# The instruction lists of all engines of a two-layer vision tower, laid out anew

**Profile.** One profiled execution on the slowest core, in us unless ns is written; L12 is line 12 of the kernel. 1 busy time (PEld: TensorE's weight loads), 2 busy tenths in 40 slices (PEclk: granted clock), 3 DMA queues, 4 the chain that ended last, 5 costly groups with the idle time before them and its releaser, 6 DMA issues. The chain is left out here.

```text
span 643.4 us, 15871 instructions
## 1 busy us (share of the span) xinstructions
PE 577.2 (90%) x5229; PEld 468.1 (73%) x5229; DVE 455.9 (71%) x2101; ACT 317.7 (49%) x849; POOL 305.1 (47%) x788
## 2 busy tenths in 40 slices
PE   7999998989998989889897979797989899988985
PEld 4677877878887877778786868786877777764542
DVE  0587686778868577768695969586868677877743
ACT  2253755628371727273746465454646373725410
POOL 1011155455553546363646465555545454656564
PEclk7999999989996989898999999899989999979999
DMA  9721000000000000000000000000000000000000
GB/s 227 180 63 45 2 23 5 21 2 28 23 9 5 24 7 23 7 21 6 21 13 14 27 0 27 0 27 0 12 0 6 0 7 1 3 2 13 7 1 13
DMA packets 11062, 14.69 MB, mean 23 GB/s; under 512 B 2160, under 2 KB 8657, under 8 KB 11017
## 3 DMA queue, kind: packets, MB, share of 16 engines
q1 hardware_dynamic: 8712, 12.44, 7.3%
q10 hardware_dynamic: 2304, 1.67, 0.9%
HBM read 12.44 MB, written 1.67 MB: 22 GB/s over the span
## 5 line engine op out<-in xcount | busy, mean ns | idle before, releaser
L521 POOL TENSOR_TENSOR spread<-moments,gain_eps 119x1 f32<-119x1 f32 x57 | 10.9, 191 | 104.1 <-DVE moments L801 104.1
L522 POOL TENSOR_TENSOR rstd<-spread,minus_half 119x1 f32<-119x1 f32 (+1 forms) x95 | 55.4, 583 | 7.5
L1729 PEld LDWEIGHTS bank_embed<-norm0T,w_qkv 128*128 128x128 f32 x456 | 55.9, 194 | 3.7 <-ACT norm0T L1328 1.0
L1729 PE MATMUL bank_embed<-norm0T,w_qkv 128*128 128x119 f32 (+1 forms) x456 | 58.0, 278 | 0.0
L565 POOL TENSOR_TENSOR feat_k<-feat_qk,consts 128x238 f32<-128x238 f32 (+1 forms) x38 | 21.9, 597 | 63.3 <-DVE feat_qk L1052 63.3
L1673 PE MATMUL bank_embed<-w_tok,patchT 128*119 128x192 f32 (+1 forms) x228 | 45.6, 354 | 0.0
L1302 ACT COPY norms2T<-bank_lin 96x476 f32<-96x476 f32 (+1 forms) x19 | 10.2, 537 | 69.7 <-PE bank_lin L1554 69.7
L522 POOL TENSOR_TENSOR rstd_h<-spread_h,minus_half 119x12 f32<-119x12 f32 x19 | 43.3, 2279 | 1.5
L1673 PEld LDWEIGHTS bank_embed<-w_tok,patchT 128*119 128x119 f32 (+1 forms) x228 | 39.5, 196 | 3.1 <-issue 1.3
L1346 ACT COPY qkT<-bank_embed 128x357 f32<-128x357 f32 (+1 forms) x76 | 32.0, 445 | 18.5 <-PE bank_embed L1738 18.5
L916 DVE TENSOR_TENSOR weightsT<-bank_lin,consts 119x476 f32<-119x476 f32 (+1 forms) x57 | 34.7, 626 | 9.1 <-PE bank_lin L1934 8.8
(11 more groups left out here) (255 smaller groups left out, 1629.7 us busy)
## 6 DMA issues: line engine op xcount, KB each, us to landing
strips<-x SPq DMA_DIRECT2D x18, 336.0 KB
out<-result ACTq DMA_DIRECT2D x18, 89.2 KB
w_qkv<-L_attn_w_qkv SPq DMA_DIRECT2D x2, 576.0 KB, 7.9
w_in_raw<-L_ffn_w_in SPq DMA_DIRECT2D x1, 768.0 KB, 12.0
w_tok_raw<-L_tok_W SPq DMA_DIRECT2D x1, 576.0 KB
w_qkv_rest<-L_attn_w_qkv SPq DMA_DIRECT2D x2, 288.0 KB, 10.0
w_o<-L_attn_w_out SPq DMA_DIRECT2D x1, 576.0 KB
w_qkv_raw<-L_attn_Wqkv SPq DMA_DIRECT2D x1, 432.0 KB
```

Source lines behind the costliest of these rows:

```text
L522: pool.tensor_tensor(rstd_out, spread, minus_half[0:ROWS, 0:spread.shape[1]], ALU.pow) \
L1729: pe.matmul(parts((E0, E1)[s], 3)[:, j, 0:r], w_qkv0[:, tile * 128:(tile + 1) * 128], norm0T[:, s, 0:r], start=j == 0, stop=False, skip_gr ...
```

**Timings so far.**

| quantity | value |
|---|---|
| median of 3 runs | 645.59 us |
| profiled execution, its own time / its span | 645.34 us / 643.4 us |
| TensorE matmuls busy | 577.2 us, 90% |
| VectorE busy | 455.9 us, 71% |
| ScalarE busy | 317.7 us, 49% |
| GpSimd busy | 305.1 us, 47% |
| mean granted clock of TensorE | 0.962 |

**Computes.**

```python
h = concat(cls_tok, patches(x) @ W.T + b)              # 128 images, 17 tokens, 192 wide
h = h + attn0(layernorm(h))                            # 12 heads of 64, the top 12 scores kept, softmax
h = h + ffn0(layernorm(h))                             # quantized: in (192 -> 2 x 512), silu(gate) * up, out
h = h + attn1(layernorm(h))                            # linear, causal: cumulative sums, 12 heads of 16
h = h + ffn1(layernorm(h))                             # 192 -> 128, relu, -> 192 -> 192, layernorm

# attn1, "the second attention"; gate comes from tanh, sin and cos of small products
q_f, k_f = elu(q) + 1, elu(k) + 1
out_num  = einsum(q_f, cumsum(k_f * v * (1 + gate)))   # v * (1 + gate): "the values' product"
out      = layernorm_of_heads(out_num / den) @ Wproj + bproj
```

**Change tried.** No step computes anything else. The order of the steps in `fill`, `steady` and `drain` is new for GpSimd, VectorE, ScalarE and TensorE. In `steady`, GpSimd does the overlap ahead of the two bias sums (h3_beta, h0), VectorE's values' product (v1) still stands right behind the gate's product, and TensorE's turn of the second attention (att1) stands behind the down projection, the first scores (dots0) and the embedding. VectorE's att1 follows the packing of scores (pack). The zero products are set at other places and in other numbers, 21 instead of 12 at the start. Shown are the four `steady` lists, the first zero products, and the end of TensorE's `drain`.

```diff
...
             steady = [
-                (4, p_wave), (5, p_h3_beta), (4, p_terms), (1, p_h0), (4, p_series), (4, p_overlap), (3, p_scaled), (3, p_rms),
-                (4, p_centred_sq), (4, p_den_sq), (4, p_rstd_h), (2, p_rstd1), (3, p_rstd2), (5, p_rstd4), (0, p_rstd0), (4, p_rstd3),
+                (4, p_wave), (4, p_terms), (4, p_series), (4, p_overlap), (5, p_h3_beta), (3, p_scaled), (3, p_rms), (1, p_h0),
+                (4, p_den_sq), (4, p_centred_sq), (4, p_rstd_h), (3, p_rstd2), (5, p_rstd4), (2, p_rstd1), (0, p_rstd0), (4, p_rstd3),
                 (3, p_feat_k),
             ]
...
             steady = [
-                (2, v_exp_sum), (3, v_amax_in), (2, v_exp_inv), (3, v_unit_in), (2, v_probs), (3, v_quant_in), (2, v_wide1), (2, v_wide0),
-                (4, v_causal1), (4, v_causal0), (5, v_out4), (4, v_causal2), (3, v_gated), (3, v_product), (4, v_v1), (3, v_umax_out),
-                (3, v_row_gain), (3, v_amax_out), (5, v_stats4), (3, v_unit_out), (3, v_quant_out), (4, v_num_sum), (4, v_den),
-                (4, v_centred), (4, v_sq_sum), (2, v_h1), (4, v_att1), (2, v_stats1), (2, v_moments1), (2, v_u_in), (3, v_h2),
-                (3, v_stats2), (3, v_moments2), (1, v_pack1), (1, v_pack0), (3, v_norms2), (5, v_moments4), (1, v_top0), (0, v_h0),
-                (0, v_stats0), (5, v_scaled4), (5, v_result), (0, v_moments0), (1, v_pack3), (1, v_fill0), (1, v_pack2), (4, v_h3),
-                (0, v_norm0), (4, v_stats3), (1, v_top1), (4, v_moments3), (1, v_score_sum), (1, v_drop0), (2, v_umax_in), (1, v_fill1),
-                (4, v_norm3), (1, v_drop1), (1, v_mix), (1, v_least), (3, v_feat_q), (1, v_shifted), (3, v_feat_k), (3, v_hidT),
+                (3, v_amax_in), (2, v_exp_sum), (3, v_unit_in), (3, v_quant_in), (2, v_exp_inv), (2, v_probs), (2, v_wide0),
+                (4, v_causal0), (5, v_out4), (5, v_stats4), (5, v_moments4), (2, v_wide1), (4, v_causal1), (3, v_gated), (3, v_product),
+                (4, v_v1), (4, v_causal2), (3, v_row_gain), (3, v_umax_out), (3, v_amax_out), (5, v_scaled4), (3, v_unit_out),
+                (3, v_quant_out), (4, v_num_sum), (4, v_den), (4, v_centred), (4, v_sq_sum), (2, v_h1), (2, v_stats1), (3, v_h2),
+                (3, v_stats2), (3, v_moments2), (2, v_moments1), (1, v_pack1), (1, v_pack0), (4, v_att1), (3, v_norms2), (1, v_top0),
+                (0, v_h0), (5, v_result), (0, v_stats0), (1, v_fill0), (2, v_u_in), (0, v_moments0), (1, v_pack3), (1, v_pack2), (4, v_h3),
+                (0, v_norm0), (1, v_top1), (4, v_stats3), (2, v_umax_in), (1, v_fill1), (1, v_score_sum), (4, v_moments3), (1, v_drop1),
+                (4, v_norm3), (1, v_drop0), (1, v_mix), (3, v_feat_q), (3, v_feat_k), (1, v_least), (3, v_hidT), (1, v_shifted),
             ]
...
             steady = [
-                (1, a_q_1), (1, a_q_0), (2, a_exp), (0, a_strips), (4, a_tanh_par), (1, a_v0), (3, a_big_in), (1, a_v1), (3, a_int_in),
-                (5, a_hid1), (3, a_in_T), (2, a_wide1), (2, a_wide0), (3, a_tanh_gate), (2, a_probsT0), (4, a_tanh_over), (4, a_tanh_int),
-                (2, a_probsT2), (2, a_probsT1), (3, a_square), (4, a_num_T), (2, a_att0), (1, a_k_1), (2, a_att1), (3, a_big_out),
-                (3, a_int_out), (1, a_k_0), (3, a_out_T), (0, a_patchT0), (4, a_att1_T), (0, a_patchT1), (3, a_norms_T), (0, a_norm0T),
-                (3, a_exp_qk), (3, a_tanh_hid), (3, a_relu_qk), (5, a_store), (4, a_norm3_T),
+                (1, a_q_1), (2, a_exp), (4, a_tanh_par), (3, a_big_in), (5, a_hid1), (3, a_int_in), (1, a_q_0), (1, a_v0), (3, a_in_T),
+                (2, a_wide1), (2, a_wide0), (3, a_tanh_gate), (2, a_probsT0), (1, a_v1), (4, a_tanh_over), (4, a_tanh_int), (2, a_probsT2),
+                (2, a_probsT1), (3, a_square), (0, a_strips), (4, a_num_T), (2, a_att0), (1, a_k_0), (2, a_att1), (3, a_big_out),
+                (3, a_int_out), (1, a_k_1), (3, a_out_T), (0, a_patchT0), (0, a_patchT1), (4, a_att1_T), (3, a_norms_T), (5, a_store),
+                (0, a_norm0T), (3, a_exp_qk), (3, a_relu_qk), (3, a_tanh_hid), (4, a_norm3_T),
             ]
...
-            multiply_zeros(L1, 12)
+            multiply_zeros(L1, 21)
...
             steady = [
-                (4, t_params), (5, t_hid1), (4, t_lin_first), (2, t_probs1), (3, t_int_in), (5, t_out4), (2, t_probs0), (4, t_lin_rest),
-                (3, t_gate), (1, t_k_main), (3, t_up), (2, t_probs2), (1, t_k_rest), (4, t_num), (2, t_att0_0), (2, t_att0_1),
-                (4, t_num_turn), (2, t_proj0_0), (2, t_proj0_1), (3, t_int_out), (0, t_patches1), (0, t_patches0), (4, t_att1),
-                (3, t_down), (1, t_dots0), (0, t_embed), (3, t_norms2), (1, t_dots1), (4, t_proj1), (3, t_qk1), (0, t_norm0), (3, t_hid),
-                (0, t_q_main), (4, t_norm3), (0, t_q_rest), (0, t_v0), (0, t_v1),
+                (4, t_params), (5, t_hid1), (4, t_lin_first), (3, t_int_in), (5, t_out4), (2, t_probs0), (3, t_up), (3, t_gate),
+                (1, t_k_main), (4, t_lin_rest), (2, t_probs2), (2, t_probs1), (1, t_k_rest), (4, t_num), (2, t_att0_0), (2, t_att0_1),
+                (4, t_num_turn), (2, t_proj0_0), (2, t_proj0_1), (3, t_int_out), (0, t_patches1), (0, t_patches0), (3, t_down),
+                (1, t_dots0), (0, t_embed), (4, t_att1), (3, t_norms2), (1, t_dots1), (4, t_proj1), (3, t_qk1), (0, t_norm0), (3, t_hid),
+                (0, t_q_main), (0, t_q_rest), (0, t_v0), (4, t_norm3), (0, t_v1),
             ]
...
-                (18, zero_products(A0, 1)), (18, t_num_turn), (18, zero_products(A0, 12)), (18, t_att1), (18, zero_products(A0, 1)),
-                (18, t_proj1), (18, zero_products(A0, 10)), (18, t_norm3), (18, zero_products(A0, 1)), (18, t_hid1),
-                (18, zero_products(A0, 1)), (18, t_out4),
...
+                (18, t_num), (18, zero_products(A0, 1)), (18, t_num_turn), (18, zero_products(A0, 22)), (18, t_att1),
+                (18, zero_products(A0, 1)), (18, t_proj1), (18, zero_products(A0, 11)), (18, t_norm3), (18, zero_products(A0, 1)),
+                (18, t_hid1), (18, zero_products(A0, 1)), (18, t_out4),
```

More of the change, by code:

```diff
@@ L646, in _ @@
[L646 to L649, removed]
@@ new lines, in _ @@
+                (1, p_scaled), (1, p_rms), (0, p_centred_sq), (0, p_den_sq), (1, once(lambda: pool.wait_ge(ld_att, 48))), (0, p_rstd_h),
+                (1, p_rstd2), (4, p_rstd0), (2, p_rstd1), (3, p_h0), (1, p_feat_k), (0, p_h3_beta), (0, p_rstd3), (1, p_wave),
+                (1, p_terms), (1, p_series), (1, p_overlap), (2, p_scaled), (2, p_rms), (1, p_centred_sq), (1, p_den_sq), (1, p_rstd_h),
+                (2, p_rstd2), (0, p_rstd4), (5, p_rstd0), (3, p_rstd1), (1, p_rstd3), (2, p_feat_k), (2, p_wave), (2, p_terms),
@@ new lines, in _ @@
+                (2, p_series), (2, p_overlap), (3, p_scaled), (3, p_rms), (4, p_h0), (2, p_den_sq), (1, p_h3_beta), (2, p_centred_sq),
+                (2, p_rstd_h), (3, p_rstd2), (6, p_rstd0), (2, p_rstd3), (4, p_rstd1), (5, p_h0), (1, p_rstd4), (3, p_wave), (3, p_feat_k),
+                (3, p_terms), (3, p_series), (3, p_overlap), (4, p_scaled), (6, p_h0), (4, p_rms), (2, p_rstd4), (3, p_den_sq),
+                (2, p_h3_beta), (2, once(wait_late)), (3, p_centred_sq), (3, p_rstd_h), (4, p_rstd2), (7, p_rstd0), (3, p_rstd3),
@@ L664, in _ @@
[L664 to L667, removed]
@@ new lines, in _ @@
+                (14, p_rstd3), (15, p_feat_k), (15, p_wave), (15, p_terms), (15, p_series), (15, p_overlap), (16, p_scaled), (16, p_rms),
+                (14, p_h3_beta), (18, p_h0), (14, p_rstd4), (15, p_centred_sq), (15, p_den_sq), (15, p_rstd_h), (16, p_rstd2),
+                (15, p_h3_beta), (17, p_rstd1), (15, p_rstd3), (16, p_feat_k), (16, p_wave), (16, p_terms), (16, p_series),
+                (16, p_overlap), (15, p_rstd4), (17, p_scaled), (17, p_rms), (16, p_centred_sq), (16, p_den_sq), (16, p_rstd_h),
@@ new lines, in _ @@
+                (17, p_rstd2), (18, p_rstd1), (16, p_rstd3), (17, p_feat_k), (17, p_wave), (17, p_terms), (17, p_series), (17, p_overlap),
+                (16, p_h3_beta), (18, p_scaled), (18, p_rms), (16, p_rstd4), (17, p_centred_sq), (17, p_den_sq), (17, p_rstd_h),
+                (18, p_rstd2), (17, p_rstd3), (17, p_h3_beta), (18, p_feat_k), (18, p_wave), (18, p_terms), (18, p_series),
+                (18, p_overlap), (18, p_centred_sq), (18, p_den_sq), (18, p_rstd_h), (17, p_rstd4), (18, p_h3_beta), (18, p_rstd3),
@@ new lines, in _ @@
+                (1, v_drop0), (1, v_score_sum), (1, v_fill1), (0, v_unit_in), (1, v_drop1), (1, v_mix), (1, v_least), (1, v_shifted),
+                (0, v_quant_in), (2, once(setup_biases)), (1, v_exp_sum), (1, v_exp_inv), (1, v_probs), (2, once(setup_w2o)), (1, v_wide0),
+                (1, v_wide1), (0, v_gated), (0, v_product), (0, v_umax_out), (0, v_row_gain), (0, v_amax_out), (0, v_unit_out),
+                (0, v_quant_out), (1, v_h1), (1, v_stats1), (2, v_pack1), (0, v_h2), (0, v_stats2), (0, v_moments2), (2, v_pack0),
```

(114 more changed lines are left out.)

247 lines of the change are left out of this document (61 added, 186 removed).

**After the run.** The kernel now needs 8.8% less time.

The changed kernel takes 592.13 us (median of 4 runs, 587.51 to 593.28), the one before 648.11 us beside it; the ratio is 0.9122, 95% interval 0.9044 to 0.92. Between the two profiled executions the gain is 57.8 us, between the medians 56.0.

A forecast was written before the change was run, and what follows sets the result against it. TensorE was taken as the engine everything else feeds. Loop waits 27 us, clock 5 us and edges 0 to 4 us made about 33 us, from 645.6 to 613 us; 8 times in 10 between 601 and 632.

The forecast's parts named there:

- the edges: Filling and draining groups: the same waits are fewer there and added zero products stand in gaps; gain 0 to 4 us.
- The two mechanisms: Loop: values' product ahead of GpSimd regains most of 1.25 us a group; att1 behind the embedding covers its 2.1 us wait.
- the loop's discount: Loop: only 80% of 33 us of waits counted, 27 us, because denser VectorE will make TensorE wait elsewhere.
- the clock: Loop: without the gap at att1 most TensorE clock dips go, perhaps 0.5 us a group, counted as 5 us.
- The other side: First scores and embedding wait themselves, 3.5 us a group, and longer zero-product tail delays the end: 650 us; slower by over 1%: 0.05.

**Why the prediction was right in kind and too small.**

**The main cause.** TensorE stopped waiting in the loop. Before, nine groups held 18.9 us of waiting for the turn of the second attention (the transpose of its output) and 11.3 us for the values' product; after, 0.2 us of waits are left in nine groups. A group takes 26.97 instead of 30.94 us. With the four new loop lists alone, the filling and draining groups (the edges) as before, the kernel took 607.27 us at a ratio of 0.938 to before: 39 of the 56 us. The edges gave the other 15 us or so, and these carried the time below the forecast's lower bound of 601 us.

**The two mechanisms were right, one of them only in part shown.** Turning the second attention behind the embedding, alone, brought a group from 30.94 to 28.89 us. Putting GpSimd's old list back, alone, lengthened the changed kernel's group from 26.97 to 28.97 us and the kernel to 609.2 us. But of these 2.0 us only 0.8 stood at the second attention's sums, behind the values' product. The other 1.2 stood at the norms of the second attention, and the trace ties them to another change in that list, which the prediction didn't name: there GpSimd works out the factor that these norms need only after the quantized layer's. The two changes were not tested apart. The values' product takes 0.35 us when it starts ahead of GpSimd's scaled product, 1.41 when it starts 0.07 us behind. The Trainium skill (SBUF — State Buffer, section "SBUF: two separate sides") calls the port pair that VectorE and GpSimd share an "exclusive lock": between a VectorE operation with two SBUF inputs and a GpSimd operation that reads SBUF, whichever starts first holds it for the whole instruction. The traces agree: the late values' product, whose two inputs are in SBUF, ends 0.2 us behind the scaled product (344.53 and 344.32 us in one group), and VectorE's mask product (weightsT), which takes one input from PSUM, needs 0.65 us beside it as without it.

**First wrong step: the loop's discount, 8 us.** The prediction took only 80% of the 33 us of loop waits, 27 us, since a denser VectorE would make TensorE wait elsewhere, and added 5 us for the clock: 32 us, where ten groups gave 40. The 80% was worked out from no row. No such waits came, though VectorE's busy share rose from 71 to 75%. Its total fell from 455.9 to 437.6 us; 13.2 of these 18.3 us are the values' product (20.3 us in 19 groups before, 7.1 after). All 33 us went, and the clock was worth more: with zero products filling the old gap, everything else as before, nine groups took 272.28 instead of 278.48 us, 0.7 us a group. Waits of 3.3 us and clock of 0.7 us make the 4.0 us measured. The worry was not idle: with the turn alone moved, VectorE's norms did make TensorE wait 0.9 us a group. The other list changes removed that, GpSimd's among them, since with its old list back the wait returned at 1.2 us.

**Second wrong step, and the larger: the edges, 11 us and more.** The prediction gave the filling and draining groups 0 to 4 us, because the same waits are fewer there. They gave 15 us: with the new loop and the old edges the kernel took 607.27 us, inside the forecast's range of 601 to 632, and with the new edges too 592.13. The material was in the trace of before. Up to group 4's turn and from group 13's turn to the end TensorE stood idle (length less the first busy figure) 17.0 and 18.3 us before, 7.1 and 7.5 us after. First before, then after:

```profile
0.00:227.93 227.93, 210.90 (x1838) 169.72 (x1838) 153.87 (x720) 115.28 (x297) 87.84 (x236) 0.96 0.18 46
506.41:643.40 136.99, 118.68 (x1025) 82.67 (x1025) 91.63 (x410) 53.25 (x156) 73.16 (x192) 0.97 0.02 5
```

```profile
0.00:217.13 217.13, 210.04 (x1873) 167.40 (x1874) 153.65 (x732) 115.40 (x298) 89.48 (x241) 0.99 0.19 49
459.90:585.60 125.70, 118.25 (x1023) 80.12 (x1021) 85.05 (x397) 52.78 (x155) 71.27 (x188) 0.99 0.02 6
```

Part of the gaps is only filled, as the last stretch has 127 zero products instead of 100. Of 30.6 us of waits for the turn in 16 places, 21.2 fell in the loop's ten groups and 9.4 outside, and other waits stood there too. The draining stretch of before and of after (TensorE's waits from 533 and from 488 us to the end; of before the three largest) shows it:

```profile
PE bank_lin L1554 <- DVE att L1092: 4.7, 3, 2.4
PE bank_att L1778 <- DVE scores L831: 2.7, 2, 2.3
PE bank_lin L1554 <- DVE norms L1033: 1.4, 3, 0.6
```

```profile
PE bank_att L1778 <- DVE h L938: 0.5, 1, 0.5
PE bank_ffn L2002 <- ACT hid1T L1464: 0.2, 1, 0.2
```

The filling groups lost clock as well. From 200 to 208 us the clock of before stood at half, after a stretch with several waits (its third number from the end), and in the changed kernel it was full:

```profile
200.00:208.00 8.00, 8.00 (x36) 8.00 (x35) 6.33 (x48) 1.85 (x6) 2.51 (x7) 0.50 0.00 0
```

```profile
200.00:208.00 8.00, 8.00 (x76) 6.66 (x74) 6.97 (x20) 7.04 (x24) 6.62 (x21) 1.00 0.01 2
```

The steps in this stretch are not the same in both, so only the clocks are compared. Nor do the old lists bring the fall each time: with the turn alone moved in the loop, and the old filling lists, the same stretch had a clock of 1.00 behind the same waits of 1.9 and 1.3 us. How the 15 us divide between filling and draining, and between waits and clock, stays open: with the old drain put back the kernel took 602.08 us, which gives the drain 10 us, but in that execution the clock was at half from 568 to 580 us, and the same lists were 6 us quicker in another kernel. That 21 first zero products instead of 12 help could not be shown either: with 12 the kernel took 591.93 us.

**The other side.** The prediction feared that first scores and embedding, no longer behind the wait, would wait themselves. Between the turns of groups 4 and 13 of the changed kernel no such wait is left; one of 0.7 us for VectorE's residual sum stands behind the loop.

**What to carry to other kernels.**

When one engine works 90% of the span and its few waits are each traced to one late producer, count those waits over the whole span, edges included, before any discount: here they were nearly all recovered. Move the waiting step behind other ready work, and let a VectorE operation with two SBUF inputs start ahead of a long GpSimd one. The waits of 2.1 us also cost clock afterwards, which filling them with products of zeros alone gets back (0.7 us a group), while the waiting itself (3.3 us) needs the new order.

**What was not expected of the hardware.**

- The mean granted clock of the loop was 0.96, part of it at 1.2 GHz, with a wait of 2.1 us before the turn in each group. It was 1.00, that is 2.4 GHz, when that wait was filled or moved, in the latter case even with waits of 1.3 and 0.9 us left in each group. The single 2.1 us wait did not bring a fall each time, so that groups of 31.2 and 30.2 us alternated.
- A VectorE instruction that started 0.16 us ahead of a GpSimd instruction of 1.34 us took 0.35 us. Starting 0.07 us behind one of 1.27 us it took 1.41 us, and 0.66 us behind, 0.83 us.
- The clock falls differ between executions of the same lists. From group 13's turn to the end the old drain took 133.7, 135.7 and 140.1 us in three kernels that turn behind the embedding, and 136.99 and 141.6 us in two that turn ahead of the down projection.
